# Graph attention: neighbour rows by DMA from stored scores, side work in PSUM banks of its own, features in single steps in the free output bank

## Chip, cores and metric

The kernel runs on one core of one Trainium2 chip. The metric is the device time of one execution in microseconds, the median of three runs. TensorE is called PE, VectorE DVE, ScalarE ACT, GpSimd POOL and SyncE, which issues most DMAs, SP.

## What is computed

Four steps follow each other on `x` (4 graphs of 512 rows and 512 columns): graph attention, a routed feed-forward step, a latent cross attention and a gated feed-forward step. The change lies in the first. For every graph it runs two layers of this, with 8 heads of 64 columns, on `ctx_512` as features; the adjacency is the layer norm of `x`, so the mask is dense:

```python
feat = jnp.einsum('nf,hfo->hno', x, W)
attn_self = jnp.einsum('hno,ho->hn', feat, a_self)
attn_neigh = jnp.einsum('hno,ho->hn', feat, a_neigh)
e = attn_self[:, :, None] + attn_neigh[:, None, :]
e = jax.nn.leaky_relu(e, 0.2) + MASK_VAL * (1.0 - adj)[None, :, :]
alpha = jax.nn.softmax(e, axis=-1)
out = jnp.einsum('hnm,hmo->hno', alpha, feat) + b[:, None, :]
out = jax.nn.elu(jnp.transpose(out, (1, 0, 2)).reshape(out.shape[1], -1))
```

## The kernel before

`gat_step` works through 8 segments, each one layer of one graph, in the order `SEGMENTS` = (layer 0, graph 0), (0, 1), (1, 0), (1, 1), (0, 2), (0, 3), (1, 2), (1, 3). A segment has 32 tiles. A tile is 128 rows of one head against all 512 neighbours; four tiles are a head, eight tiles a pair of heads. So there are 256 tiles, 64 heads and 32 pairs, all counted from 0. Every engine has one list of instructions that it executes in order, written out by a loop over steps `i`; what belongs to tile `i` and to its pair is put at fixed distances (`CHUNKS`, `ROWS`, `BACK`, `INVERSE`, `DIVIDE`, `LOW_EXP`), counted in steps from the first tile of the pair.

A tile takes this way. ACT adds self and neighbour term and applies the leaky ReLU in one Prelu (line 412): its input is a PSUM bank `neigh_ps` that holds the neighbour terms of the head in every partition, its bias the self term of each row. DVE adds the mask and takes the row maximum (line 570). ACT takes Exp with the sum (line 418). PE turns the tile in four pieces into a bank of `turn_ps` (line 325), DVE copies it to `probs_t` (line 517), four steps after line 570 of the same tile (`LAG`). When a pair has its eight tiles, PE multiplies with the features in four chunks at steps 9, 11, 13 and 15 into `out_ps` (line 336, `attend`). The reciprocals of the sums are widened by POOL (line 243), turned by PE (`rows`) and copied by ACT (line 428); DVE divides (line 523); ACT (line 433) and POOL (lines 227 to 231) do the ELU.

Beside the tiles stands side work. `neighbour` (line 307) turns a column of neighbour terms, broadcast, for each head: four pieces on PE. `self_terms` (line 285) makes self and neighbour terms of the next segment at step 14, with the nodes as stationary operand: 4 products for layer 0, 16 for layer 1, each stored by the profile as two instructions. `feature` (line 296) makes the features of the next segment, 128 rows at a time, at steps 17, 20, 23 and 26, with four chunks each for layer 1 and one for layer 0; DVE adds the bias (line 509). `vector` makes the attention vectors of a layer, `latent` (line 317) is a product for a later step, `back` turns outputs of layer 1 for `x`. All of this, the neighbour turnings excepted, takes its turn in the same two `turn_ps` banks as the tiles: `begin` waits until DVE has emptied the use two places before. The mask of the next graph is made by DVE in 17 steps (lines 461 to 478), one in each of 17 consecutive tiles.

POOL has a second task: the butterflies of the down weights (line 623) and their scaling (line 628), in four quarters, a few steps after each ELU. SP loads and stores them: `butterflies.store` waits for POOL and then for its own store to land, `butterflies.load` fetches the next quarter, 1 MB and a broadcast scale. In SP's list they stand behind the store and load of the latent product, and nothing else of this step is behind them:

```python
for n in range(LATENTS):
    store_latent(n)
    if n + 1 < LATENTS:
        load_latent(n + 1)
    if n in (1, 2, 4):
        butterflies.store(sp, n // 2)
        butterflies.load(sp, n // 2 + 1)
```

At the start SP loads the four graphs of `x`, the weights of layer 1, the first latent operands and the 4 MB `ffn_w1` of the routed step one after the other.

Of the kernel before, what the change touches and what calls it, by code (L numbers as in the profile page):

```python
# [26 lines left out]
P = 128  # L27
# [45 lines left out]
def gat_step(nc, sem, d, x_res, ident, ident_ready, ffn_w1, ffn_loaded):  # L73

    with ExitStack() as ctx:
# [20 lines left out]
        self_neigh = sb("g_self_neigh", [P, 2, NT, 2 * GH])  # L96
        NE = 5
# [11 lines left out]
        neigh_ps = [ps(f"g_neigh_ps{i}", [P, N]) for i in range(2)]  # L109
# [4 lines left out]
        x_loaded = [sem(f"g_x_loaded{b}") for b in range(B)]  # L114
        v_loaded, w_loaded = [sem("g_v0_loaded"), sem("g_v1_loaded")], [sem("g_w0_loaded"), sem("g_w1_loaded")]
        bias_loaded, ctx_loaded = sem("g_bias_loaded"), [sem(f"g_ctx_loaded{b}") for b in range(B)]
        q_loaded = sem("g_q_loaded")
        q_stored = [sem("g_q_stored0"), sem("g_q_stored1")]
        stats_done, var_done = sem("g_stats_done"), sem("g_var_done")
        var_ready, std_done, rstd_done = sem("g_var_ready"), sem("g_std_done"), sem("g_rstd_done")  # L120
        mask_step, neigh_filled = sem("g_mask_step"), sem("g_neigh_filled")
# [11 lines left out]
        MASK_AT = (None, 12, 98, 130)  # L133
        LAG = NT
        CHUNKS, ROWS, BACK = (9, 11, 13, 15), 14, 24
        INVERSE, ROW_COPY, DIVIDE, LOW_EXP = 12, 17, 18, 19
        STEPS = TILES + BACK + LAG + 1

        def extras(i):
            segment, step = i // SEG, i % SEG  # L140
            found = []
            if i == 5:
                found.append(("vector", 1))
            pair = (i - ROWS) // PT
            if (i - ROWS) % PT == 0 and 0 <= pair < PAIRS:
                found.append(("rows", pair))
            pair = (i - BACK) // PT
            if (i - BACK) % PT == 0 and 0 <= pair < PAIRS and SEGMENTS[pair // GP][0] == 1:
                found.append(("back", pair))
            if step == 6 and i < TILES:  # L150
                found.append(("latent", segment))
            if segment + 1 < len(SEGMENTS):
                if step == 14:
                    found.append(("self", segment + 1))
                if step in (17, 20, 23, 26):
                    found.append(("feature", segment + 1, (step - 17) // 3))
            return found

        order = [("vector", 0), ("self", 0)] + [("feature", 0, t) for t in range(NT)]
        for i in range(STEPS):  # L160
            order += ([("tile", i)] if i < TILES else []) + extras(i)
# [14 lines left out]
        def _(sp):  # L176
            def load_x(b):
                sp.dma_start(x_res[:, b * NT:(b + 1) * NT, :], d["x"][b].rearrange("(t p) c -> p t c", p=P)
                             ).then_inc(x_loaded[b], 16)

            def load_context(g):
                if g >= 2:
                    sp.wait_ge(turned, use_of["feature", SEGMENTS.index((0, g - 2)), NT - 1] + 1)
                sp.dma_start(ctx_t[:, g % 2, :], d["ctx_t"][g]).then_inc(ctx_loaded[g], 16)

            def load_latent(n):
                if n:
                    sp.wait_ge(turned, use_of["latent", n - 1] + 1)
# [4 lines left out]
            def store_latent(n):  # L193
                sp.wait_ge(turn_free, freed("latent", n))
# [27 lines left out]
        def _(pool):  # L222
# [16 lines left out]
            for pair in range(PAIRS):  # L239
                pool.wait_ge(rsum_ready, pair + 1)  # L240
                if pair:
                    pool.wait_ge(turned, use_of["rows", pair - 1] + 1)
# [8 lines left out]
        def _(pe):  # L251
            def begin(u):
                if u >= 2 and order[u - 2][0] == "rows":
                    pe.wait_ge(rows_copied, order[u - 2][1] + 1)
                elif u >= 2:
                    pe.wait_ge(turn_free, freed_by[u - 1])
                return turn_ps[u % 2]

            def vector(layer):
                out = begin(use_of["vector", layer])  # L260
                pe.wait_ge(v_loaded[layer], 16 * (2 - layer))
# [5 lines left out]
                last.then_inc(turned, 1)  # L267

            def source(segment, c, t):
                layer, graph = SEGMENTS[segment]  # L270
                at = slice(t * P, (t + 1) * P)
                return ctx_t[:, graph % 2, at] if layer == 0 else hidden_t[:, graph % 2, c, at]

            def self_terms(segment):
                layer, graph = SEGMENTS[segment]
                out = begin(use_of["self", segment])
                pe.wait_ge(turn_free, freed("vector", layer))
                if layer == 0:
                    pe.wait_ge(ctx_loaded[graph], 16)
                else:  # L280
                    pe.wait_ge(elu_ready, GP * (SEGMENTS.index((0, graph)) + 1))
                chunks = (1, KD)[layer]
                for t in range(NT):
                    for c in range(chunks):
                        last = pe.matmul(out[:, t * 2 * GH:(t + 1) * 2 * GH], source(segment, c, t),
                                         vectors[layer][:, c, :], start=(c == 0), stop=(c == chunks - 1))
                last.then_inc(turned, 1)

            def feature(segment, t):
                layer, graph = SEGMENTS[segment]  # L290
                out = begin(use_of["feature", segment, t])
                if t == 0:
                    pe.wait_ge(w_loaded[layer], 16)
                chunks = (1, KD)[layer]
                for c in range(chunks):
                    last = pe.matmul(out[:, :], source(segment, c, t), weights[layer][:, c, :],
                                     start=(c == 0), stop=(c == chunks - 1))
                last.then_inc(turned, 1)

            def neighbour(head):  # L300
                segment, h = head // GH, head % GH
                if h == 0:
                    pe.wait_ge(turn_free, freed("self", segment))
                if head >= 2:
                    pe.wait_ge(relu_ready, NT * (head - 1))
                for t in range(NT):
                    last = pe.transpose(neigh_ps[head % 2][:, t * P:(t + 1) * P],  # L307
                                        self_neigh[:, segment % 2, t, GH + h:GH + h + 1].to_broadcast([P, P]),
                                        ident[:, :])
                last.then_inc(neigh_filled, 1)  # L310

            def latent(n):
                out = begin(use_of["latent", n])
# [5 lines left out]
                last.then_inc(turned, 1)  # L319
# [1674 lines left out]
```

## Time and profile before

| | us |
|---|---|
| median of three runs (2162.9, 2168.17, 2167.84) | 2167.84 |
| the profiled execution | 2163.3 |
| its span, first to last instruction | 2161.5 |
| tiles of the graph attention, first Prelu to last | 20.46 to 559.20 |
| PE busy in the span | 1934.9 (90%) |
| DVE busy | 1327.6 (61%) |
| ACT busy | 983.9 (46%) |
| POOL busy | 830.5 (38%) |

The shares are averages over four steps with different limits. Busy times of PE are modelled from pipelined matmuls, so two that overlap are best measured from start to start. An idle time in the profile is put down to what ended it.

### The profile page before, as it was taken

To read this page: it belongs to the slowest core of one execution; us is meant where nothing else is said; L and a number is where in the kernel's file an instruction comes from. 1 tells how busy PE (TensorE), PEld (TensorE's weight loads), DVE (VectorE), ACT (ScalarE), POOL (GpSimd) and SP (SyncE) were. 2 spreads that over 40 slices of the span, in tenths; PEclk is the share of its full clock that TensorE was granted. 3 is DMA by queue.
4 is the path that set the end of the run, shared out by engine and by line. 5 is a ranking of instruction groups with operands and counts; after the bars stand their busy time and mean duration, and the time that the engine had idled before them with its cause. 6 is when DMAs were issued, how large, how long until landed. Compare 5 with 4: busy or idle time off the path is not lost. (4 is left out here: it accounts for less than half of the span.)

```text
span 2161.5 us, 25745 instructions
## 1 busy us (share of the span) xinstructions
PE 1934.9 (90%) x9052; PEld 1404.0 (65%) x9052; DVE 1327.6 (61%) x2709; ACT 983.9 (46%) x2082; POOL 830.5 (38%) x556
## 2 busy tenths in 40 slices
PE   5899788999569579989999999999679999999998
PEld 4455444454246357768888888888447777777776
DVE  6966787667650457667777777777553443343334
ACT  4767566667461145555555555555232212122121
POOL 0445454555400034455565565556102222232222
PEclk7999988999879689999999999999889999999999
DMA  7001010010250255545555555552100010000002
GB/s 263 18 13 53 1 53 13 23 44 2 86 202 0 105 141 173 158 142 162 161 154 148 143 162 146 144 161 82 62 0 30 15 30 15 30 30 15 30 1 78
DMA packets 73582, 177.54 MB, mean 82 GB/s; under 512 B 8304, under 2 KB 34160, under 8 KB 67696
## 3 DMA queue, kind: packets, MB, share of 16 engines
q1 hardware_dynamic: 70656, 166.13, 25.8%
q10 hardware_dynamic: 2800, 9.77, 1.3%
q8 instruction: 74, 1.21, 0.2%
q14 instruction: 52, 0.43, 0.1%
HBM read 98.80 MB, written 26.74 MB: 58 GB/s over the span
## 5 line engine op out<-in xcount | busy, mean ns | idle before, releaser
L1185 POOL TENSOR_SCALAR x_expo<-x_expo,x_rsums 128x512 f32<-128x512 f32 x256 | 400.6, 1573 | 349.6 <-DVE x_rsums L1429 348.7
L1335 ACT ACTIVATE x_expo<-x_score_ps,x_neg_max 128x512 f32<-128x512 f32 x256 | 176.5, 689 | 211.1 <-DVE x_neg_max L1424 211.1
L1638 POOL TENSOR_TENSOR f_z_low<-f_z,f_z_high 128x512 fp32r<-128x512 f32 x64 | 83.5, 1304 | 454.9 <-ACT f_z_high L1765 454.9
L418 ACT ACTIVATE g_expo<-g_expo,g_neg_max 128x512 f32<-128x512 f32 x256 | 184.1, 719 | 119.5 <-DVE g_neg_max L570 119.0
L1840 DVE SCALAR_TENSOR_TENSOR f_z<-f_up_ps,f_scale_now,f_silu 128x512 f32<-128x512 f32 x64 | 48.0, 750 | 302.5 <-PE f_up_ps L1689 294.1
L325 PEld LDWEIGHTS g_turn_ps<-ident,g_expo 128*128 128x128 f32 x1024 | 118.0, 148 | 166.9 <-DVE g_probs_t L517 106.7
L1475 DVE TENSOR_TENSOR x_probs_low<-x_turn_ps,x_probs_high 128x512 fp32r<-128x512 f32 x256 | 176.5, 690 | 63.3 <-ACT x_probs_high L1368 62.6
L325 PE MATMUL g_turn_ps<-ident,g_expo 128*128 128x128 f32 x1024 | 172.7, 296 | 37.8 <-DVE g_probs_t L517 33.6
L1272 PE MATMUL x_out_ps<-x_o_now,x_latent_high 128*128 128x512 f32 x512 | 193.0, 418 | 4.3 <-DVE x_res L1489 2.3
L1424 DVE TENSOR_REDUCE x_neg_max<-x_score_ps 128x1 f32<-128x512 f32 x256 | 169.8, 685 | 40.0 <-PE x_score_ps L1198 38.3
L1847 DVE TENSOR_TENSOR x_res<-x_res,f_down_ps 128x512 f32<-128x512 f32 x256 | 171.9, 685 | 29.1 <-PE f_down_ps L1700 28.7
L570 DVE CUSTOM_DVE_ANT_0 g_expo<-g_relu_ps,g_mask 128x512 f32<-128x512 f32 x256 | 174.3, 681 | 11.4 <-ACT g_relu_ps L412 11.4
L517 DVE COPY g_probs_t<-g_turn_ps 128x512 f32<-128x512 f32 x256 | 173.7, 679 | 2.5 <-PE g_turn_ps L325 2.3
L412 ACT ACTIVATE g_relu_ps<-g_neigh_ps,g_self_neigh 128x512 f32<-128x512 f32 x256 | 165.7, 647 | 9.5 <-PE g_neigh_ps L307 9.5
L1368 ACT ACTIVATE x_probs_high<-x_turn_ps 128x512 fp32r<-128x512 f32 x256 | 153.4, 599 | 7.6 <-PE x_turn_ps L1257 2.9
L1761 ACT ACTIVATE f_silu<-f_gate_ps,f_scale_now 128x512 f32<-128x512 f32 x64 | 44.1, 690 | 247.4 <-PE f_gate_ps L1689 247.4
L336 PE MATMUL g_out_ps<-g_probs_t,g_feat 128*64 128x512 f32 x512 | 146.7, 655 | 0.8 <-DVE g_probs_t L517 0.8
L1198 PE MATMUL x_score_ps<-x_k_stack,x_q_stack 128*128 128x512 f32 x512 | 141.0, 396 | 1.8 <-ACT x_expo L1335 1.8
L1257 PEld LDWEIGHTS x_turn_ps<-ident,x_expo 128*128 128x128 f32 x1024 | 121.8, 143 | 24.4 <-issue 9.5
L1257 PE MATMUL x_turn_ps<-ident,x_expo 128*128 128x128 f32 x1024 | 136.1, 277 | 0.5 <-POOL x_expo L1185 0.4
L243 POOL COPY g_rsum_wide<-g_rsums 128x512 f32<-128x512 f32 x32 | 19.6, 611 | 302.7 <-DVE g_rsums L535 302.7
L1700 PE MATMUL f_down_ps<-f_w_low,f_z_high 128*128 128x512 f32 x256 | 108.1, 422 | 18.7 <-DVE x_res L1847 12.4
(211 smaller groups left out, 4234.3 us busy)
## 6 DMA issues: line engine op xcount, KB each, us to landing
x_k_stack<-x_k_made SPq DMA_DIRECT2D x128, 256.0 KB, 4.8
x_o_now<-o_split SPq DMA_DIRECT2D x24, 1024.0 KB, 5.1
x_q_stack<-x_q_made SPq DMA_DIRECT2D x128, 128.0 KB, 2.4
x_w_now<-w_split SPq DMA_DIRECT2D x24, 640.0 KB, 4.1
o_split<-x_o_now SPq DMA_DIRECT2D x8, 1024.0 KB, 8.2
f_raw<-in_up_gate SPq DMA_DIRECT2D x16, 512.0 KB, 3.8
w_split<-x_w_now SPq DMA_DIRECT2D x8, 640.0 KB, 5.0
x_res<-in_x SPq DMA_DIRECT2D x4, 1024.0 KB, 15.1
```

The costliest lines, as they stand in the source:

```text
L325: last = pe.transpose(out[:, c * P:(c + 1) * P], expo[:, i % NE, c * P:(c + 1) * P], ident[:, :])
L412: act.activation(relu_ps[i % 2][:, :], neigh_ps[head % 2][:, :], ACT.Prelu, bias=self_neigh[:, segment % 2, t, head % GH:head % GH + 1], a ...
L418: act.activation(expo[:, n % NE, :], expo[:, n % NE, :], ACT.Exp, bias=neg_max[:, n % 8:n % 8 + 1], scale=-1.0, accum_out=sums[:, n // PT ...
L517: dve.tensor_copy(probs_t[:, pair % 2, a, :, t * P:(t + 1) * P], source[:, :].rearrange("p (k n) -> p k n", k=NT)).then_inc(turn_free, 1)
L570: dve.tensor_tensor_reduce(expo[:, i % NE, :], relu_ps[i % 2][:, :], mask[:, SEGMENTS[segment][1] % 2, i % NT, :], -1.0, BIG, ALU.add, ALU ...
L1185: pool.tensor_scalar(expo[:, n % NE, :], expo[:, n % NE, :], rsums[:, n % 8:n % 8 + 1], None, ALU.mult).then_inc(probs_ready, 1)
L1257: last = pe.transpose(turn_ps[n % 2][:, c * P:(c + 1) * P], expo[:, n % NE, c * P:(c + 1) * P], ident[:, :])
L1272: last = pe.matmul(out_ps[:, :], latent_split[v][:, (2 * m + a) % LS, t * P:(t + 1) * P], o_now[:, m % 2, w, a, :], start=(a == 0 and n == 0),
L1335: act.activation(expo[:, n % NE, :], score_ps[n % 2][:, :], ACT.Exp, bias=neg_max[:, n % 8:n % 8 + 1], accum_out=sums[:, n % 8:n % 8 + 1]) ...
L1424: dve.tensor_reduce(neg_max[:, n % 8:n % 8 + 1], score_ps[n % 2][:, :], AX.X, ALU.max, negate=True).then_inc(max_ready, 1)
L1475: dve.tensor_tensor(probs_split[LOW][:, head % 2, :, at], turn_ps[n % 2][:, :].rearrange("p (k n) -> p k n", k=NT), probs_split[HIGH][:, h ...
L1847: dve.tensor_tensor(x_res[:, b * NT + t, :], x_res[:, b * NT + t, :], down_ps[t % 2][:, :], ALU.add).then_inc(down_free, 1)
```

## The change

The scores of a segment are now made with the attention vectors as stationary operand, so that they come out as 16 rows of 512 (`scores`). DVE copies them to `rows_made`, SP stores them to DRAM (`store_scores`), and for each head SP loads its row into all 128 partitions of one of four `neigh` buffers in SBUF (`load_neighbours`), three heads ahead. The Prelu reads that buffer. The self terms are turned back to columns (`cols`). The neighbour turnings are gone, and their two PSUM banks, now `side_ps`, take all side work, in an order of its own; `turn_ps` is left to the tiles, and DVE empties the side banks five steps later (`SIDE_LAG`). The features of the next segment are made in single chunks at steps 10, 12, 14 and 14 of each pair, in the output bank that the pair does not use, and copied at step 18. The mask steps of graphs 2 and 3 are spread over 30 tiles. SP's list is written out by steps; the butterflies stand in it at steps 63, 119 and 175, followed by the neighbour loads of the next steps. The loads of graphs 1 to 3 of `x` stand behind the first scores and four neighbour loads and share one semaphore, the first six loads of ACT's queue share another, and `ffn_w1` is loaded in the routed step. Some lines move by a step (`BACK`, `DIVIDE`, `LOW_EXP`, `latent`). Of `scores`, `cols` and `feature` only the new form is shown.

```diff
-        self_neigh = sb("g_self_neigh", [P, 2, NT, 2 * GH])
-        NE = 5
+        self_cols = sb("g_self_cols", [P, 2, NT, GH])
+        rows_made = sb("g_rows_made", [2 * GH, N])
+        NR, NE = 4, 5
+        neigh = sb("g_neigh", [P, NR, N])
...
-        neigh_ps = [ps(f"g_neigh_ps{i}", [P, N]) for i in range(2)]
+        side_ps = [ps(f"g_side_ps{i}", [P, N]) for i in range(2)]
...
-        MASK_AT = (None, 12, 98, 130)
-        CHUNKS, ROWS, BACK = (9, 11, 13, 15), 14, 24
-        INVERSE, ROW_COPY, DIVIDE, LOW_EXP = 12, 17, 18, 19
+        LAG, SIDE_LAG = NT, 5
+        CHUNKS, ROWS, BACK = (9, 11, 13, 15), 14, 25
+        FEATURE_CHUNKS, FEATURE_COPY = (10, 12, 14, 14), 18
+        INVERSE, ROW_COPY, DIVIDE, LOW_EXP = 12, 17, 19, 20
+        SELF, COLS, LATENT = 15, 23, 3
+
+        def mask_at(graph, n):
+            return 12 + n if graph == 1 else 97 + 32 * (graph - 2) + n * 30 // MASK_STEPS
+
+        def pair_at(i, at):
+            pair = (i - at) // PT
+            return pair if (i - at) % PT == 0 and 0 <= pair < PAIRS else None
+
+        def feature_at(i, at):
+            pair = pair_at(i, at)
+            return (pair // GP + 1, pair % GP) if pair is not None and pair // GP + 1 < len(SEGMENTS) else None
...
+            def store_scores(segment):
+                sp.wait_ge(side_free, freed("scores", segment))
+                sp.dma_start(d["score_rows"][segment], rows_made[:, :]).then_inc(scores_stored, 16)
+
+            def load_neighbours(head):
+                if head >= NR:
+                    sp.wait_ge(relu_ready, NT * (head - NR + 1))
+                sp.wait_ge(scores_stored, 16 * (head // GH + 1))
+                sp.dma_start(neigh[:, head % NR, :], d["score_rows"][head // GH, GH + head % GH].partition_broadcast(P)
+                             ).then_inc(neigh_loaded[head % NR], 16)
...
             load_x(0)
+            store_scores(0)
+            for head in range(NR):
+                load_neighbours(head)
             load_context(1)
             load_x(1)
             sp.dma_start(weights[1][:, :, :], d["W1"]).then_inc(w_loaded[1], 16)
             load_x(2)
             load_x(3)
             load_latent(0)
-            sp.dma_start(ffn_w1[:, :, :], d["ffn_w1"]).then_inc(ffn_loaded, 16)
             load_context(2)
-            sp.wait_ge(turned, use_of["vector", 1] + 1)
+            sp.wait_ge(side_filled, use_of["vector", 1] + 1)
             butterflies.load(sp, 0)
-            load_context(3)
-            for n in range(LATENTS):
-                store_latent(n)
-                if n + 1 < LATENTS:
-                    load_latent(n + 1)
-                if n in (1, 2, 4):
-                    butterflies.store(sp, n // 2)
-                    butterflies.load(sp, n // 2 + 1)
+            for i in range(NT, TILES):
+                segment, step = i // SEG, i % SEG
+                if step == SELF + 5 and segment + 1 < len(SEGMENTS):
+                    store_scores(segment + 1)
+                if i % NT == 0 and i // NT + NR - 1 < HEADS:
+                    load_neighbours(i // NT + NR - 1)
+                if i == SEG + SELF:
+                    load_context(3)
+                if step == LATENT + 6:
+                    store_latent(segment)
+                    if segment + 1 < LATENTS:
+                        load_latent(segment + 1)
+                if i - 7 in (PT * SPREAD, 2 * PT * SPREAD, 3 * PT * SPREAD):
+                    s = (i - 7) // (PT * SPREAD) - 1
+                    butterflies.store(sp, s)
+                    butterflies.load(sp, s + 1)
             butterflies.store(sp, B - 1)
...
+            def scores(segment):
                 layer, graph = SEGMENTS[segment]
+                out = begin("scores", segment)
+                pe.wait_ge(side_free, freed("vector", layer))
+                if layer == 0 and graph:
+                    pe.wait_ge(ctx_loaded[graph - 1], 16)
+                elif layer:
                     pe.wait_ge(elu_ready, GP * (SEGMENTS.index((0, graph)) + 1))
                 chunks = (1, KD)[layer]
+                for c in range(chunks):
+                    source = ctx_t[:, graph % 2, :] if layer == 0 else hidden_t[:, graph % 2, c, :]
+                    last = pe.matmul(out[0:2 * GH, :], vectors[layer][:, c, :], source,
+                                     start=(c == 0), stop=(c == chunks - 1))
+                last.then_inc(side_filled, 1)
+
+            def cols(segment):
+                out = begin("cols", segment)
+                pe.wait_ge(side_free, freed("scores", segment))
                 for t in range(NT):
+                    last = pe.transpose(out[:, t * GH:(t + 1) * GH], rows_made[0:GH, t * P:(t + 1) * P],
+                                        ident[0:GH, 0:GH])
+                last.then_inc(side_filled, 1)
+
+            def feature(segment, t, c):
                 layer, graph = SEGMENTS[segment]
+                pair = GP * (segment - 1) + t
+                at = slice(t * P, (t + 1) * P)
                 chunks = (1, KD)[layer]
...
+                if c == 0:
+                    if segment == 0:
+                        if t >= 2:
+                            pe.wait_ge(feature_ready, t - 1)
+                    elif pair:
+                        pe.wait_ge(divided, pair)
+                    elif segment:
+                        pe.wait_ge(feature_ready, NT)
+                    if layer == 0 and graph:
+                        pe.wait_ge(ctx_loaded[graph - 1], 16)
+                if layer == 1 and t == 0:
+                    pe.wait_ge(elu_ready, GP * SEGMENTS.index((0, graph)) + c + 1)
+                source = ctx_t[:, graph % 2, at] if layer == 0 else hidden_t[:, graph % 2, c, at]
+                last = pe.matmul(out_ps[(pair + 1) % 2][:, :], source, weights[layer][:, c, :],
+                                 start=(c == 0), stop=(c == chunks - 1))
+                if c == chunks - 1:
+                    last.then_inc(feature_filled, 1)
 
...
             def turn(i):
-                out = begin(use_of["tile", i])
+                if i >= 2:
+                    pe.wait_ge(turn_free, i - 1)
                 pe.wait_ge(exp_done, i + 1)
...
             def attend(pair, k):
                 segment, q = pair // GP, pair % GP
                 if k == 0:
-                    pe.wait_ge(turn_free, freed("tile", pair * PT + PT - 1))
+                    pe.wait_ge(turn_free, pair * PT + PT)
                     if pair >= 2:
                         pe.wait_ge(divided, pair - 1)
+                    pe.wait_ge(feature_ready, NT + min(pair, PAIRS - GP))
...
-                        act.wait_ge(turn_free, freed("self", segment))
+                        act.wait_ge(side_free, freed("cols", segment))
                     if t == 0:
-                        act.wait_ge(neigh_filled, head + 1)
+                        act.wait_ge(neigh_loaded[head % NR], 16 * (head // NR + 1))
...
-                    act.activation(relu_ps[i % 2][:, :], neigh_ps[head % 2][:, :], ACT.Prelu,
-                                   bias=self_neigh[:, segment % 2, t, head % GH:head % GH + 1], alpha=SLOPE
+                    act.activation(relu_ps[i % 2][:, :], neigh[:, head % NR, :], ACT.Prelu,
+                                   bias=self_cols[:, segment % 2, t, head % GH:head % GH + 1], alpha=SLOPE
...
-                if t % NT == 0:
-                    dve.wait_ge(x_loaded[t // NT], 16)
+                if t == 0:
+                    dve.wait_ge(x_loaded, 16)
+                if t == NT:
+                    dve.wait_ge(x_rest, 16 * (B - 1))
...
+            def scores_copy(segment):
+                source = filled("scores", segment)
+                if segment:
+                    dve.wait_ge(scores_stored, 16 * segment)
+                    dve.wait_ge(side_filled, use_of["cols", segment - 1] + 1)
+                dve.tensor_copy(rows_made[:, :], source[0:2 * GH, :]).then_inc(side_free, 1)
+
+            def cols_copy(segment):
+                source = filled("cols", segment)
+                dve.tensor_copy(self_cols[:, segment % 2, :, :], source[:, 0:NT * GH].rearrange(
+                    "p (t h) -> p t h", t=NT)).then_inc(side_free, 1)
 
...
             def feature_copy(segment, t):
-                source = filled("feature", segment, t)
+                pair = GP * (segment - 1) + t
...
+                dve.wait_ge(feature_filled, NT * segment + t + 1)
+                dve.tensor_tensor(feat[:, segment % 2, t, :], out_ps[(pair + 1) % 2][:, :],
+                                  bias[:, SEGMENTS[segment][0], :], ALU.add).then_inc(feature_ready, 1)
...
             variances(0, first)
             vector_copy(0)
+            scores_copy(0)
             inverse_roots(0, first)
             for step, t in mask_of(0):
                 step(t)
-            self_copy(0)
+            cols_copy(0)
             dve.wait_ge(mask_step, MASK_STEPS)
...
-            for i in range(STEPS + LAG):
+            for i in range(STEPS + SIDE_LAG):
                 if i < NT:
                     feature_copy(0, i)
-                elif 0 <= i - LAG < STEPS:
...
+                elif i - LAG < TILES:
+                    tile_copy(i - LAG)
...
             down_weights.load(sp, 1)
             down_weights.load(sp, 2)
+            sp.dma_start(ffn_w1[:, :, :], d["ffn_w1"]).then_inc(w1_loaded, 16)
             down_weights.store(sp, 0)
```

## Rows read from the trace of the kernel before

**Rows 1.** Busy time by engine in nine stretches; columns as in the first line.

```profile
core 0: us, PE busy (x) PEld busy (x) DVE busy (x) ACT busy (x) POOL busy (x), PEclk, DMA share, GB/s
0.00:20.46 20.46, 4.96 (x22) 4.78 (x23) 11.07 (x29) 1.49 (x2) 0.19 (x4) 1.00 0.90 326
20.46:93.01 72.55, 56.14 (x263) 35.02 (x262) 59.73 (x150) 48.83 (x103) 12.56 (x10) 0.84 0.29 107
93.01:159.47 66.46, 61.76 (x319) 33.16 (x318) 45.22 (x111) 46.31 (x106) 35.10 (x24) 0.97 0.07 22
159.47:228.11 68.64, 63.62 (x322) 35.01 (x321) 45.81 (x112) 46.39 (x105) 35.47 (x23) 0.95 0.15 42
228.11:301.24 73.13, 57.34 (x286) 31.57 (x285) 60.23 (x132) 47.32 (x106) 30.40 (x20) 0.88 0.00 1
301.24:373.56 72.32, 57.79 (x283) 31.23 (x282) 60.56 (x131) 47.39 (x107) 35.84 (x23) 0.86 0.17 49
373.56:440.54 66.98, 61.81 (x319) 33.49 (x318) 45.23 (x111) 46.31 (x106) 39.47 (x26) 0.97 0.16 43
440.54:509.83 69.29, 63.81 (x322) 35.78 (x321) 45.81 (x112) 46.39 (x105) 33.45 (x22) 0.95 0.03 10
509.83:560.48 50.65, 44.31 (x270) 24.75 (x269) 44.80 (x110) 46.07 (x106) 29.21 (x19) 1.00 0.08 23
```

**Rows 2.** Waits, 20.46 to 581.65: us in all, times, longest.

```profile
ACT g_expo L418 <- DVE g_neg_max L570: 119.0, 90, 4.6
...
DVE g_feat L509 <- PE g_turn_ps L296: 43.7, 18, 2.9
...
DVE g_head_out L523 <- PE g_out_ps L336: 31.8, 29, 2.9
```

**Rows 3.** Timeline of PE in segment 1: start, duration, instructions.

```profile
113.59 1.08 PE L336 MATMUL g_out_ps<-g_probs_t,g_feat 128*64 128x512 f32 x4
114.60 0.66 PE L325 MATMUL g_turn_ps<-ident,g_expo 128*128 128x128 f32 x4
...
131.31 3.70 PE L296 MATMUL g_turn_ps<-g_w,g_hidden_t 128*128 128x512 f32 x8
134.84 0.60 PE L325 MATMUL g_turn_ps<-ident,g_expo 128*128 128x128 f32 x4
135.28 0.60 PE L307 MATMUL g_neigh_ps<-ident,g_self_neigh 128*128 128x128 f32 x4
```

**Rows 4.** Groups by line, 20.46 to 581.65: busy us, mean ns, idle before.

```profile
L412 ACT ACTIVATE g_relu_ps<-g_neigh_ps,g_self_neigh 128x512 f32<-128x512 f32 x256 | 165.7, 647 | 9.5 <-PE g_neigh_ps L307 9.5
...
L433 ACT ACTIVATE g_low<-g_head_out 128x512 f32<-128x512 f32 x32 | 20.1, 628 | 31.5 <-DVE g_head_out L523 31.5
...
L428 ACT ACTIVATE g_low<-g_turn_ps 128x512 f32<-128x512 f32 x32 | 19.1, 597 | 24.7 <-PE g_turn_ps L346 18.6 <-POOL g_head_out L231 6.1
...
L461 DVE TENSOR_SCALAR g_mask<-x_res,g_mean_var,g_rstd 128x512 f32<-128x512 f32 x12 | 9.8, 813 | 0.0
```

**Rows 5.** Timeline of the start, DVE and PE.

```profile
26.65 1.28 DVE L440 BATCH_NORM_STATS2 g_stats<-x_res 128x6 f32<-128x512 f32 x2
...
40.55 7.01 PE L265 MATMUL g_turn_ps<-g_a_blocks,g_room 128*128 128x16 f32 x32 [1.27 <-DVE g_probs_t L517]
```

**Rows 6.** Timeline around tile 68, segment 2: ACT, POOL and SP.

```profile
166.09 0.66 ACT L412 ACTIVATE g_relu_ps<-g_neigh_ps,g_self_neigh 128x512 f32<-128x512 f32 x1
...
175.76 4.54 POOL L628 TENSOR_TENSOR g_room<-g_room,b_scale 128x2048 f32<-128x2048 f32 x1
...
180.32 0.58 SPq L609 DMA_DIRECT2D down_turned<-g_room  x1
185.66 0.56 SPq L604 DMA_DIRECT2D g_room<-in_down_t  x1
...
188.32 0.43 SPq L195 DMA_DIRECT2D q_latent<-g_q_latent  x1
```

**Rows 7.** DMA issues of 165 to 195: KB each, us to landing.

```profile
q_latent<-g_q_latent SPq DMA_DIRECT2D x1, 64.0 KB, 3.9
```

More of the change, by code:

```diff
@@ L143, in extras @@
                 found.append(("vector", 1))
[L144 to L150, printed above, removed]
-                found.append(("latent", segment))
[L152 to L156, printed above, removed]
-            return found
-        order = [("vector", 0), ("self", 0)] + [("feature", 0, t) for t in range(NT)]
-        for i in range(STEPS):
-            order += ([("tile", i)] if i < TILES else []) + extras(i)
+            if pair_at(i, ROWS) is not None:
+                found.append(("rows", pair_at(i, ROWS)))
+            if pair_at(i, BACK) is not None and SEGMENTS[pair_at(i, BACK) // GP][0] == 1:
+                found.append(("back", pair_at(i, BACK)))
+            if step == LATENT and segment < len(SEGMENTS):
+                found.append(("latent", segment))
+            if segment + 1 < len(SEGMENTS) and step in (SELF, COLS):
+                found.append(("scores" if step == SELF else "cols", segment + 1))
+            return found
+        order = [("vector", 0), ("scores", 0), ("cols", 0)] + [use for i in range(STEPS) for use in extras(i)]
         use_of = {use: u for u, use in enumerate(order)}
@@ L255, in begin @@
                 elif u >= 2:
-                    pe.wait_ge(turn_free, freed_by[u - 1])
-                return turn_ps[u % 2]
+                    pe.wait_ge(side_free, freed_by[u - 1])
+                return side_ps[u % 2]
             def vector(layer):
-                out = begin(use_of["vector", layer])
-                pe.wait_ge(v_loaded[layer], 16 * (2 - layer))
+                out = begin("vector", layer)
+                pe.wait_ge(w_loaded[layer], (96, 32)[layer])
                 turned_w = (w0_turned, room)[layer]
@@ L292, in feature @@
-                if t == 0:
-                    pe.wait_ge(w_loaded[layer], 16)
+                pair = GP * (segment - 1) + t
+                at = slice(t * P, (t + 1) * P)
                 chunks = (1, KD)[layer]
[L295 to L310, printed above, removed]
+                if c >= chunks:
+                    return
@@ L342, in rows @@
             def rows(pair):
-                out = begin(use_of["rows", pair])
+                out = begin("rows", pair)
                 pe.wait_ge(wide_ready, pair + 1)
@@ L347, in rows @@
                                         ident[:, :])
-                last.then_inc(turned, 1)
+                last.then_inc(side_filled, 1)
             def back(pair):
-                out = begin(use_of["back", pair])
+                out = begin("back", pair)
                 pe.wait_ge(elu_ready, pair + 1)
@@ L355, in back @@
                                         ident[:, :])
[L356 removed]
+                last.then_inc(side_filled, 1)
             pe.wait_ge(ident_ready, 16)
             vector(0)
[L360 to L362 removed]
+            scores(0)
+            cols(0)
             for t in range(NT):
[L364 removed]
+                feature(0, t, 0)
             for i in range(STEPS):
                 if i < TILES:
[L367 to L368 removed]
@@ L369, in _ @@
                     turn(i)
                 for k, at in enumerate(CHUNKS):
-                    if (i - at) % PT == 0 and 0 <= (i - at) // PT < PAIRS:
-                        attend((i - at) // PT, k)
-                for kind, *which in extras(i):
+                    if pair_at(i, at) is not None:
+                        attend(pair_at(i, at), k)
+                for c, at in enumerate(FEATURE_CHUNKS):
+                    if feature_at(i, at):
+                        feature(*feature_at(i, at), c)
@@ L374, in _ @@
+                for kind, which in extras(i):
                     if kind == "vector":
-                        vector(*which)
+                        vector(which)
                     elif kind == "rows":
-                        rows(*which)
+                        rows(which)
                     elif kind == "back":
-                        back(*which)
-                    elif kind == "self":
-                        self_terms(*which)
-                    elif kind == "latent":
-                        latent(*which)
+                        back(which)
+                    elif kind == "scores":
+                        scores(which)
+                    elif kind == "cols":
+                        cols(which)
```

197 lines of the change are left out of this document (85 added, 112 removed).

## Prediction

> **What bounds the kernel now.** I read the stretches of the graph attention first, each from the first Prelu of one segment to that of the next [rows 1]. Its tiles run from 20.46 to 560.48, 540 of 2161.5 us, and after them only one load changes, so these stretches are what counts. No engine is full there: in the last one, which prepares no next segment, 32 tiles take 50.65 us with ACT at 46.07. Where a layer-1 segment is prepared they take 66.46, 68.64, 66.98 and 69.29, with DVE at 45 and ACT at 46: 16 to 19 us more than the last stretch, with hardly more work on either. Where a mask is prepared they take 73.13 and 72.32, DVE at 60. Then I read the waits [rows 2]. ACT's Exp waits 119.0 us for DVE; DVE waits for PE in its turn: 43.7 us for features, 31.8 for attention outputs. So the three engines go in lockstep, and what breaks the step is PE work in one piece, in the same two banks (`turn_ps`) as the tiles. Four feature chunks start at 131.31 and the next turning at 134.84: 3.53 us, 0.88 a chunk. A turning packed closely takes 0.44 (134.84 to 135.28), an attend 1.01 (113.59 to 114.60) [rows 3].
>
> **Removed and moved.** Neighbour turnings: 8 a segment at 0.44 are 3.5 us of PE, most of it beside other work. Self terms become scores: for layer 1 four chunks of 512 columns, as many as one feature, so 3.53 us (layer 0: 0.88), and eight-row turnings that I bound between 0 and 0.44 each group; the piece is as large as before and now has two banks of its own. Features go from four pieces of 3.53 us to sixteen of 0.88 beside the attends, at most two in a step, in the output bank that is free until the next pair. Per pair PE then has 8 turnings, 4 attends, 4 chunks and the rows: 8 x 0.44 + 4 x 1.01 + 4 x 0.88 + 0.44 = 11.5 us. A turning waits for DVE's copy two tiles before, and DVE needs it two iterations later, so a step of 2.7 us (turning, two chunks, rows) is absorbed and scores of 3.53 are not.
>
> **Stretches that prepare layer 1, worked from both sides.** Upwards: the last stretch is 12.66 us a pair [rows 1]. Added are 8 Prelus that read SBUF instead of PSUM. No row has that operation; the nearest are a copy from PSUM at 597 ns and an Exp from SBUF at 628 [rows 4], so 31 ns each, 0.25 us a pair (bounds 0 and twice that, since Prelu at 647 from PSUM is itself 50 above the copy [rows 4]; I take 31, the one pair of rows that differs mainly in the source). The feature copy existed before, but not in the last stretch: about 0.4 us of it shows. So 13.3 a pair, 53.2, plus scores 3.5 and some 0.8 for the latent product: 57.5. Downwards: 66.46 less the feature waits of some 10 us, which is what 43.7 comes to in the four such stretches, and 2 to 3 of the others: 54. I take 56 each: 224 against 271.4, a gain of 47 (bounds 62 each, if PE keeps the idle share it has, gain 23; 53 each, gain 59).
>
> The Trainium skill speaks against the SBUF source ("VectorE: DVE Perf Modes", section on the TRN2 errata): its table has a fixed 224 cycles for ScalarE from SBUF to SBUF and 172 from PSUM to SBUF. At that table's 1.2 GHz this is an estimate of 43 ns, 11 us over 256 Prelus where the rows give 8; by it the forecast would be 3 us later. The rows agree in sign.
>
> **Mask stretches.** Seventeen steps of about 0.8 us (L461 at 813 ns is one of four kinds [rows 4]) are spread over 30 tiles instead of 17 in a row. They stay on DVE and DVE is late there, so 13 us remain: 53 + 13 - 1 = 65 each against 73.13 and 72.32. Gain 15.5 (6 to 24; some will still meet a POOL operation and wait for it).
>
> **Start.** Here the change takes. `vector(0)` waits for six loads instead of two, DVE copies the scores ahead of the mask: some 2 us (bounds 0 and 3). The three other loads of x now follow a store, its landing and four broadcasts in SP's queue: about 5.25 MB from 17 us on, at the 326 GB/s of the first row [rows 1] 16 us, so 33 us, where statistics first ran at 26.65 [rows 5] and would now at 29. That is 4 us more. In return the 7.01 us of `vector(1)` [rows 5] no longer wait for a turning bank, and the latent product precedes them: 2 to 3 us back; the rest of the stretch gains 1. Net -3 (-8 to +3). The last stretch: 0 (+-2), its Prelus against its neighbour turnings. The tail (divide and BACK one step later): -0.5. The 4 MB of the routed step's weights, once loaded in the shade of the start, now load inside that step, in whose first part nothing but its own loads uses the queue: -0.5 (-3 to 0).
>
> Sum so far: 47 + 15.5 - 3 + 0 - 1 = 58.5 us gained.
>
> **The wait that is added.** The neighbour loads stand in SP's one list, and SP executes it in order. At i = 63, 119 and 175 stands `butterflies.store`: SP waits until POOL has scaled its quarter of the down weights, then until the store has landed, then issues 1 MB and the scale. The next line is the load of head 19, 33 or 47, needed by ACT at tile 76, 132 or 188; heads up to 18 are loaded by then. In the trace of before the same chain can be timed: Prelu of tile 68 at 166.09; POOL waits for that pair's sums, does elu, a butterfly and the scaling, which ends at 175.76 + 4.54 = 180.30, 14.2 us later [rows 6]. Nothing in POOL's list changes. Store issued at 180.32, load at 185.66, the next item of the list, `store_latent`, at 188.32 [rows 6]. It landed 3.9 us later, behind that megabyte [rows 7]: 192.2. A broadcast of 256 KB in its place lands about 0.7 us after that, 12.6 us past POOL's end. So tile 76 starts 14.2 + 12.6 = 26.8 us after tile 68 instead of 13.3: 13.5 us, in which ACT, DVE and PE stand still. Before, nothing urgent was queued behind that store. Three times 13.5 are 40.5; POOL's chain is 1 us longer for the middle one, where it met a mask; and restarting PE costs perhaps 1 us each (0 to 2: granted clocks of 0.84 to 1.00 in [rows 1] show what a broken rhythm costs). Together 44.5 us (36 to 50).
>
> **The sum.** 58.5 - 44.5 = 14 us: 2163.3, the profiled execution (its span of 2161.5 and 1.8 around it), becomes 2149. The three runs of before lie at 2162.9, 2167.84 and 2168.17, so the median is up to 4.5 us above the profiled one; I put 2151.
>
> **Rivals.** (a) The stalls do not bite: POOL, with less waiting ahead of it, ends well before tile 76, or the store lands at once. For it: the tile loop only needs 13 us of cover. Against it: the chain is POOL's own work and two transfers, and a faster tile loop reaches tile 76 earlier, not later. It gives 2163 - 58 = 2105 (12%). (b) Slower: the tile loop does not come apart. PE may still start a turning only after DVE's copy two tiles before, and if the four stretches gain only 23 and the masks 6, the rest -6, the gain is 23 and the stalls of 44.5 outweigh it: 2163 + 21 = 2184. It decides from the point at which the loop gains less than 44 us, that is, from stretches above 59 us. For it: PE's work a pair, 11.5, is close to ACT's, so there is little to catch up with. 21%. (c) Gain and stalls cancel, within 6.5 us of before: 19%. (d) That the broadcasts themselves are late everywhere I leave at 2%, within (b): each is issued three heads, some 18 us, ahead, and even behind a megabyte a transfer landed in 3.9 us [rows 7].
>
> **How the numbers follow.** The forecast, gain with three stalls, has 48%; its own range is 2128 to 2156. With (a) 12%, (b) 21% and (c) 19%: faster by over 0.3% 60%, within 0.3% (6.5 us, about what a measurement of this kernel can tell) 19%, slower 21%. The range takes in most of (b) and of the unknown costs and leaves out (a) and the far end of (b): 2116 to 2182.
>
> **What would show each step.** Three gaps of 10 us or more on ACT, at the Prelu of tiles 76, 132 and 188, with a DMA into `g_neigh` as releaser, and SP waiting for POOL's scaling just before: the stalls. The stretches that prepare layer 1 at 56 us without their gap, and DVE's wait for features near 0: the decoupling. Prelu at 0.68 us: the SBUF source. Statistics resumed at about 33 us on a load of x: the start. The prediction is wrong if head 19 lands before tile 75 ends, or if the stretch without a gap is still above 60 us.

## The result, and the profile after

The changed kernel takes 2131.13 us (median of 4 runs) against 2165.37: a ratio of 0.9842, interval 0.9811 to 0.9872, 34 us less. Forecast was 14 less. The measured time lies inside the stated range of 2116 to 2182; the gain is more than twice the one forecast. The profiled execution has a span of 2129.0 against 2161.5, 32.5 less, and the steps below are made against that.

The same stretches as in [rows 1], from the first Prelu of one segment to that of the next, in the view of busy time by engine of the kernel after (same columns):

```profile
23.83:95.47 71.64, 52.51 (x218) 32.07 (x220) 59.29 (x148) 49.61 (x102) 12.44 (x10) 0.70 0.36 121
95.47:149.91 54.44, 50.84 (x262) 24.90 (x259) 46.13 (x113) 47.08 (x107) 32.22 (x22) 1.00 0.19 57
149.91:222.76 72.85, 57.69 (x271) 27.73 (x269) 46.34 (x113) 47.07 (x106) 35.80 (x23) 0.91 0.23 69
222.76:282.07 59.31, 49.38 (x262) 24.72 (x262) 58.57 (x133) 48.00 (x105) 33.00 (x22) 1.00 0.13 39
282.07:353.23 71.16, 48.09 (x248) 23.92 (x249) 59.84 (x132) 47.92 (x107) 35.30 (x23) 0.90 0.27 78
353.23:420.31 67.08, 50.55 (x252) 24.50 (x251) 45.81 (x113) 46.83 (x107) 38.10 (x24) 0.91 0.26 75
420.31:480.13 59.82, 56.37 (x273) 27.40 (x273) 45.78 (x113) 47.00 (x106) 32.72 (x22) 0.98 0.17 48
480.13:532.08 51.95, 44.64 (x250) 23.53 (x249) 45.91 (x112) 46.62 (x104) 32.44 (x21) 1.00 0.16 47
532.08:551.65 19.57, 10.75 (x56) 4.95 (x56) 6.60 (x12) 3.46 (x9) 11.46 (x9) 0.83 0.00 0
```

In the fourth row DVE is busy for 58.57 of 59.31 us: that stretch, 73.13 before, is now as long as DVE's own work. The third, fifth and sixth are far longer than their neighbours of the same kind, with no more work in them. The view of waits, 18 to 560, says why:

```profile
DVE g_expo L620 <- ACT g_relu_ps L452: 75.7, 27, 12.8
ACT g_expo L458 <- DVE g_neg_max L620: 47.9, 65, 7.6
ACT g_relu_ps L452 <- DMA g_neigh<-score_rows: 41.8, 3, 15.1
ACT g_low L468 <- PE g_side_ps L386: 38.2, 18, 3.7
...
DVE g_stats L482 <- DMA x_res<-in_x: 6.9, 1, 6.9
```

ACT's Exp waits 47.9 for DVE where it waited 119.0 [rows 2]; DVE's waits for features and attention outputs are gone from the list. New are three waits of ACT for a neighbour row, 41.8 us in all, and one of DVE for x, 6.9 at the start. ACT's wait for the widened reciprocals (`rows`) has doubled, from 18.6 [rows 4] to 38.2. The timeline of ACT at the first of the three, and of POOL and SP behind it:

```profile
171.34 0.68 ACT L452 ACTIVATE g_relu_ps<-g_neigh,g_self_cols 128x512 f32<-128x512 f32 x1
...
185.57 0.69 ACT L452 ACTIVATE g_relu_ps<-g_neigh,g_self_cols 128x512 f32<-128x512 f32 x1 [12.82 <-DMA g_neigh<-score_rows]
...
168.01 4.53 POOL L680 TENSOR_TENSOR g_room<-g_room,b_scale 128x2048 f32<-128x2048 f32 x1
...
172.56 0.59 SPq L661 DMA_DIRECT2D down_turned<-g_room  x1
177.92 0.57 SPq L656 DMA_DIRECT2D g_room<-in_down_t  x1
178.53 2.14 SPq L657 DMA_DIRECT2D b_scale<-in_L_ffn_Wscale_dp  x1
180.77 1.33 SPq L216 DMA_DIRECT2D g_neigh<-score_rows  x3
```

The two Prelus are tiles 75 and 76. POOL ends its scaling at 172.54, SP stores, waits, loads, and only at 180.77 issues the row that tile 76 needs; tile 76 starts 13.0 us after POOL's end (forecast 12.6). The other two waits, at tiles 132 and 188, are 15.10 and 13.91 us.

### The profile page after: what moved, and what is told of

Same layout as the page of the kernel before. It is cut to its first block and busy times, and to the rows that moved or that the text cites. A ratio compares the mean times of both kernels' runs of the same rounds, so it can differ in the third digit from the quotient of the medians.

```text
span 2129.0 us, 25212 instructions
## 1 busy us (share of the span) xinstructions
PE 1877.9 (88%) x8708; PEld 1349.0 (63%) x8708; DVE 1328.1 (62%) x2717; ACT 988.2 (46%) x2082; POOL 829.7 (39%) x556
## 5 line engine op out<-in xcount | busy, mean ns | idle before, releaser
L458 ACT ACTIVATE g_expo<-g_expo,g_neg_max 128x512 f32<-128x512 f32 x256 | 182.7, 713 | 48.4 <-DVE g_neg_max L620 47.9
L452 ACT ACTIVATE g_relu_ps<-g_neigh,g_self_cols 128x512 f32<-128x512 f32 x256 | 172.5, 674 | 54.7 <-DMA g_neigh<-score_rows 41.8
L1477 DVE TENSOR_REDUCE x_neg_max<-x_score_ps 128x1 f32<-128x512 f32 x256 | 169.8, 685 | 38.8 <-PE x_score_ps L1251 37.4
L1814 ACT ACTIVATE f_silu<-f_gate_ps,f_scale_now 128x512 f32<-128x512 f32 x64 | 44.1, 689 | 248.5 <-PE f_gate_ps L1742 248.5
L1753 PE MATMUL f_down_ps<-f_w_low,f_z_high 128*128 128x512 f32 x256 | 108.0, 422 | 19.0 <-DVE x_res L1900 12.9
```

What stands on the lines that cost most here:

```text
L458: act.activation(expo[:, n % NE, :], expo[:, n % NE, :], ACT.Exp, bias=neg_max[:, n % 8:n % 8 + 1], scale=-1.0, accum_out=sums[:, n // PT ...
L1753: last = pe.matmul(down_ps[t % 2][:, :], z_split[w][:, b % 2, t * P:(t + 1) * P], split[m][:, i, 2 * KD * P:WCOLS], start=(n == 0), stop=( ...
```

## Experiments

All are made from the kernel after, except e4. Each is timed beside the kernel before.

**e1_store_later: are the three gaps the order of SP's list?**

```diff
-                if i - 7 in (PT * SPREAD, 2 * PT * SPREAD, 3 * PT * SPREAD):
-                    s = (i - 7) // (PT * SPREAD) - 1
+                if i - 21 in (PT * SPREAD, 2 * PT * SPREAD, 3 * PT * SPREAD):
+                    s = (i - 21) // (PT * SPREAD) - 1
```

> The changed kernel with one number moved: the butterflies stand in SP's list at steps 77, 133 and 189 instead of 63, 119 and 175, behind the loads of the heads that tiles 76 to 91, 132 to 147 and 188 to 203 need. If the three gaps come from the order of SP's list, ACT's wait for g_neigh (41.8 us in three times) goes to near 0 and the time falls by 38 to 44 us, to about 2090. Rival, the broadcasts themselves are late because a megabyte of butterflies is under way: the gaps only move to other tiles and the time stays within 10 us of 2131.

Measured: 2091.66 us, ratio 0.966 (0.9646 to 0.9675), 39.5 less than the kernel after. The wait for `g_neigh` is not in its list of waits any more; the three stretches take 58.2, 63.0 and 53.1. The megabyte still moves at the same time (SP issues its store at 172.28 and the next load at 178.26, where the kernel after has 172.56 and 177.92), so the broadcasts are not late by themselves: it was the order. These are the two mask stretches of e1, which show what they take without a stall:

```profile
207.85:267.16 59.31, 49.40 (x262) 24.74 (x262) 58.56 (x133) 48.01 (x106) 33.02 (x22) 1.00 0.16 48
267.16:330.15 62.99, 47.53 (x248) 24.18 (x249) 60.80 (x132) 48.03 (x107) 35.41 (x23) 0.95 0.27 79
```

**e2_mask_in_a_row and e4_before_mask_spread: did spreading the mask steps make those stretches shorter?** e2 takes the spreading out of the kernel after, e4 puts it alone into the kernel before.

```diff
-            return 12 + n if graph == 1 else 97 + 32 * (graph - 2) + n * 30 // MASK_STEPS
+            return (None, 12, 98, 130)[graph] + n
```

> The changed kernel with the masks of graphs 2 and 3 made in 17 consecutive tiles again, as before the change. The stretches with a mask gained 13.8 and 16.9 us without their stall, where 8 each was forecast. If the gain comes from spreading the steps into DVE's idle time, they lose 6 to 14 us each and the time rises by 12 to 28 us, to 2143 to 2159. Rival, it comes from the side work leaving the banks of the tiles: the time rises by 4 us at most.

> The kernel before with only the masks of graphs 2 and 3 spread over 30 tiles. If spreading alone fills DVE's idle time, the two stretches of 73.13 and 72.32 us lose 6 to 14 us each and the time falls from 2165 to between 2138 and 2153. Rival, spreading pays only where the side work no longer stands between the tiles: the time stays within 4 us of the kernel before.

Measured: e2 2133.20 us (0.9859, 0.9841 to 0.9876), 2 more than the kernel after; e4 2164.48 (0.9992, 0.9979 to 1.0005), no change. The spreading is worth next to nothing in either kernel: in e2 the two mask stretches take 2.4 us and some 3 us longer, and the whole kernel 2. This is the first mask stretch of e2, masks in a row, by busy time:

```profile
223.32:284.99 61.67, 51.74 (x262) 25.80 (x262) 59.16 (x133) 48.09 (x106) 33.24 (x22) 0.94 0.13 37
```

DVE is busy for 59.16 of 61.67. Wherever the steps stand, DVE fills the stretch, once nothing else stops it.

**e5_side_work_in_line, e8_side_copies_at_four and e9_in_line_copies_at_four: what are banks of their own worth?** e5 adds waits on PE, so that side work and tiles follow each other as if they shared two banks (`in_line` is called at the head of `begin` and, in `turn`, before the wait for Exp).

```diff
+            line = [use for i in range(STEPS) for use in ([("tile", i)] if i < TILES else []) + extras(i)]
...
+            def in_line(*use):
...
+                kind, which = line[place[use] - 2]
+                if kind == "tile":
+                    pe.wait_ge(turn_free, which + 1)
+                elif kind == "rows":
+                    pe.wait_ge(rows_copied, which + 1)
+                else:
+                    pe.wait_ge(side_free, freed(kind, which))
```

> The changed kernel with waits added on PE, so that rows, scores, cols, latent, back and vector stand in one line with the tiles as before: each use waits until the use two places ahead of it has been emptied, whichever banks they have. Features stay in single chunks in the output bank. If banks of their own were what the stretches gained by, this gives back 20 to 44 us, to 2151 to 2175. Rival, it was the size of the feature pieces: 10 us at most, to 2141.

Measured: 2184.57 us (1.0084, 1.0054 to 1.0114), 53 more than the kernel after, outside both expectations, and its last stretch takes 59.7 us to the last Prelu, where the kernel before took 49.4. So the added line was worse than the old one: DVE empties the side banks five steps behind, before it was four. e8 sets that lag to four alone, e9 has the lag of four and the line.

```diff
-        LAG, SIDE_LAG = NT, 5
+        LAG, SIDE_LAG = NT, 4
```

> The changed kernel with SIDE_LAG 4: DVE empties the side banks four steps behind instead of five. It is the control for the next run. If the lag of five is only slack, the time stays within 4 us of 2131; if DVE then meets side work that PE has just begun, it rises by 5 to 15 us.

> Side work in one line with the tiles, as in e5_side_work_in_line, but with DVE emptying it four steps behind, as in the kernel before. In e5 the last stretch took 59.7 us, 10 more than in the kernel before, so the lag of five made the line worse than it was there. If sharing the line is what the kernel before lost by, this still gives back 20 to 40 us against the control, mostly in the stretches with a mask; if e5 measured only the longer lag, it comes within 8 us of the control.

Measured: e8 2133.88 us (0.9847, 0.9831 to 0.9864), e9 2153.84 (0.994, 0.9925 to 0.9956): the line costs 20 us with the old lag. The first mask stretch, e8 first:

```profile
224.25:283.59 59.34, 49.84 (x263) 24.79 (x262) 58.53 (x133) 47.77 (x106) 32.99 (x22) 1.00 0.14 39
```

```profile
229.84:295.71 65.87, 55.07 (x268) 26.96 (x266) 57.99 (x133) 47.89 (x105) 33.71 (x23) 0.92 0.12 35
```

DVE does the same work, 58 us, in 65.87 instead of 59.34. The two mask stretches lose 6.5 and some 3 us, the first 3.6, the last 2.7, those that prepare layer 1 between -0.8 and 1.4 each, with their gaps taken off.

**e3_feature_in_one_piece: was it the size of the feature pieces?**

```diff
-        FEATURE_CHUNKS, FEATURE_COPY = (10, 12, 14, 14), 18
+        FEATURE_CHUNKS, FEATURE_COPY = (14, 14, 14, 14), 18
```

> The changed kernel with the four feature chunks of a pair all at step 14, in one piece of 3.53 us, still in the free output bank. If the size of the piece is what broke the rhythm, each of the 16 pieces for layer 1 costs about 2.3 us (43.7 us of waits before the change), and the time rises by 25 to 40 us, to 2156 to 2171. Rival, it was the bank that the piece shared with the tiles: the time rises by 8 us at most.

Measured: 2152.23 us (0.994, 0.9926 to 0.9955), 21 more, between the two. The stretches that prepare layer 0, where a piece is a single chunk, lose 3 to 4 us too, as much as the others: what they share is that the piece stands just ahead of the `rows` of step 14. Its waits name that:

```profile
ACT g_low L468 <- PE g_side_ps L386: 65.3, 29, 4.4
```

65.3 us where the kernel after has 38.2. The run therefore does not price the size by itself; the place ahead of `rows` is part of the 21.

**e11_turnings_put_back: what were the neighbour turnings worth on PE?**

```diff
+                if i % NT == NT - 1 and i // NT + 2 < HEADS:
+                    for c in range(NT):
+                        pe.transpose(turn_ps[i % 2][:, c * P:(c + 1) * P], ident[:, :], ident[:, :])
                 pe.wait_ge(exp_done, i + 1)
```

> The changed kernel with four turnings of the identity put on PE ahead of every fourth tile's turning, where the neighbour turnings stood: PE's 62 x 0.44 us of work come back, into a bank that the tile's own turning then overwrites, and nothing waits for them. One bank order costs 20 us (e9 against e8) and one piece 21 (e3), of a gain of some 75 in the stretches without the gaps. If PE's time is what the rest is, the time rises by 10 to 27 us, to 2141 to 2158. Rival, as forecast, these turnings lie beside other work: 5 us at most.

Measured: 2136.86 us (0.9875, 0.9859 to 0.9892), 6 more than the kernel after, close to the rival's 5: of 27 us of PE work some 21 lay beside other work.

**e6_x_first and e7_store_later_x_first: the start, and both moves together.**

```diff
             load_x(0)
+            sp.wait_ge(w_loaded[0], 96)
+            for b in range(1, B):
+                load_x(b)
             store_scores(0)
...
-            load_x(1)
...
-            load_x(2)
-            load_x(3)
```

e7 has this edit and that of e1.

> The changed kernel with the loads of graphs 1 to 3 of x in SP's list ahead of the first scores, once ACT's six loads have landed. If the wait of DVE's statistics for x (6.95 us) is a loss of its own, the time falls by 4 to 7 us, to 2124 to 2127. Rival, the 7 us of attention vectors on PE that follow set the end of the start anyway: the time stays within 2 us of 2131.

> Both moves in one kernel: butterflies at steps 77, 133 and 189, and the loads of x ahead of the first scores. If both mechanisms hold and do not touch each other, the gains add: 42 and 5 us, to about 2084, ahead of both kernels. Rival, the second gain is hidden: the time is that of the first move alone, about 2089.

Measured: e6 2122.78 us (0.9797, 0.9777 to 0.9818), 8.4 less than the kernel after and more than the 4 to 7 expected; e7 2081.46 (0.9609, 0.9589 to 0.9629), 49.7 less, where the single gains add to 47.9. The wait for x was a loss of its own: the first stretch falls from 71.6 to 64.2 us, while its first Prelu comes 1.3 us later (25.09 against 23.83). That is 6.2 us by the start of the second segment, about the wait of 6.9; where the rest of the 8.4 comes from no run tells apart. The granted clock does not set this stretch: it takes 64.2 us at a mean of 0.95 in e6 and at 0.80 in e7.

**e10_rows_ahead: what comes late next.** In e7 the longest wait of ACT for PE is this one:

```profile
ACT g_low L468 <- PE g_side_ps L386: 34.6, 17, 2.7
```

e10 is e7 with the rows one step earlier:

```diff
-        CHUNKS, ROWS, BACK = (9, 11, 13, 15), 14, 25
+        CHUNKS, ROWS, BACK = (9, 11, 13, 15), 13, 25
```

> e7_store_later_x_first with the rows turned at step 13, ahead of the two feature chunks of step 14. ACT's copy of the rows waits 34.6 us for PE in e7, in 17 of 32 pairs, behind those chunks. If that wait is what comes late now, it falls below 12 us and the time by 10 to 22 us, to 2060 to 2071. Rival, PE is full in the four stretches that prepare layer 1 and the wait only moves: within 5 us of 2081.

Measured: 2069.96 us, ratio 0.9556 (0.954 to 0.9572), 11.5 less than e7 and 95 to 97 us less than the kernel before. ACT's wait for the rows falls to 3.3 us; what leads ACT's waits in e10 is DVE again, with 58.8 us in 79 waits for the row maximum.

## Why the prediction was right and wrong

Gains are positive. The third column takes the stretches of the kernel after and puts each stall down with the length of its gap; the fourth takes the stretches of e1, which has no stalls, and puts down as stalls the difference of the two spans, 2129.0 against 2091.6.

| step | forecast, us | gaps taken off, us | by e1, us |
|---|---|---|---|
| four stretches that prepare layer 1 | +47 | +44.1 | +48.6 |
| two mask stretches | +15.5 | +30.7 | +23.2 |
| start | -3 | -2.5 | -3.5 |
| last stretch | 0 | -1.3 | -1.3 |
| three stalls | -44.5 | -42.6 | -37.4 |
| tail, routed step and what follows | -1 | +4.1 | +2.9 |
| sum | +14 | +32.5 | +32.5 |

A gap is here counted by what it exceeds the usual 1.32 us between two Prelus: 171.34 to 185.57 is 14.23, less 1.32 is 12.9; the others are 15.7 and 14.0. Taken off the stretches that hold them, they leave the four at 54.44, 59.95, 53.08 and 59.82, and the mask stretches at 59.31 and 55.46. The last figure cannot be the time of that stretch without its stall, as DVE is busy for 59.84 us in it; e1 has 62.99. (The 16.9 us in the expectation of e2 rest on the same figure.) So the fourth column is the one to go by: the masks gained 7.7 us more than forecast, the stalls cost 7.1 less, and the tail with what follows is 3.9 better.

**The step that failed is "13 us remain: 53 + 13 - 1 = 65 each"** for the mask stretches. It added the mask's price to the time of a stretch without a mask, 53. But in those 53 us DVE works for only 45 to 46 [rows 1 has 45 for such a stretch], and the mask runs on DVE. Its steps fill that idle time: 46 + 13 = 59. Without stalls the two stretches take 59.31 and 62.99, with DVE busy for 58.56 and 60.80 (e1). The forecast said itself that DVE is late there, and then counted as if it were idle as often as elsewhere. This term is 7.7 of the 18.5 us by which the sum missed. The steps need not be spread for it, as e2 and e4 show. What kept DVE from filling its time before was in part the side work in the tiles' line: e9 against e8 puts 6.5 and some 3 us of the two stretches back.

**The price of the stalls failed too, in the words "in which ACT, DVE and PE stand still"**, for the stall at tile 132. Its gap is the longest, 17.00 us, but its stretch lost only 8.2 (71.16 against 62.99 in e1), where the other two lost 14.6 and 13.9. DVE did not stand still in it: it was busy for 7.49 of the 17.00 us, against 3.10 of 14.23 and 3.21 of 15.33 in the other two. The longest piece is a mask step beside POOL's scaling, which lasted from 286.15 to 290.72:

```profile
287.48 3.52 DVE L503 TENSOR_SCALAR g_mask<-x_res,g_mean_var,g_rstd 128x512 f32<-128x512 f32 x1
```

The same operation takes 0.54 us at 304.85, with POOL idle. In e1 it takes 3.52 us as well, again beside the scaling, but there ACT's Exp waits 3.85 us behind it; in the kernel after it lay in the stall. That the scaling holds it up is read from this overlap, and no run moved the scaling. The three stalls cost 37.4 us by the spans, 39.5 by the medians of e1, where 44.5 was forecast: 5 to 7 us of the miss.

**The stalls held** in place and cause: SP's list behind POOL's scaling, tiles 76, 132 and 188. The wait 12.6 us past POOL's end was 13.0. Rival (a), that they do not bite, is out; so is (d).

**The layer-1 stretches held**: 56 each was forecast; the mean is 56.8 with the gaps taken off and 55.7 in e1. The two that carry `back` are 5 to 6 us longer than the other two, which the forecast did not tell apart. One claim in their working did not hold: "a step of 2.7 us (turning, two chunks, rows) is absorbed". ACT's wait for the rows behind the two chunks doubled, and with the rows ahead of them the four stretches are 11.3 us shorter in e10 than in e7. So the sum held with this loss in it.

**The clock**: the granted clock rose with the change, from 0.88 and 0.86 in the two mask stretches [rows 1] to 1.00 and 0.95 in e1; the line of e9 takes the first from 1.00 to 0.92. In the kernel before, PE is busy for only 1.31 us between 244.35 and 248.41, and from there to 252.47 the mean granted clock is 0.54, mostly the lower of the two levels (1.2 GHz). The attend at 253.94 takes 1.86 us at a mean clock of 0.57, and DVE waits 2.01 us for it; the one at 242.83, at 2.4 GHz, took 1.08. So part of what the mask stretches gained may be PE at its higher level. No run changes the clock alone, and its share stays open.

**Prelu from SBUF**: forecast 0.68 us, measured in the groups by line:

```profile
L452 ACT ACTIVATE g_relu_ps<-g_neigh,g_self_cols 128x512 f32<-128x512 f32 x256 | 172.5, 674 | 54.7 <-DMA g_neigh<-score_rows 41.8 <-DVE g_self_cols L544 12.9
```

674 ns against 647 [rows 4], 27 more; the rows' 31 was close. The table of the Trainium skill ("VectorE: DVE Perf Modes", section on the TRN2 errata) gives an estimate of 43, in the same direction; its two columns are for results written to SBUF, where these Prelus write to a PSUM bank. The measurement decides.

**The start** came out as a sum, not in its parts, which is luck. Statistics resumed at 35.51 against 33, later than thought, and the first Prelu is 3.4 us late instead of 2; what follows made up for it. **The routed step** did not pay for the moved 4 MB: from the stage's end to the last instruction the kernel takes 1577.35 us against 1579.85, and the tail 19.57 against 21.17. No run takes these two apart, and from the stage's end on e1, e6, e7 and e10 take between 1574 and 1583 us, so the 2.5 is no more than runs differ by.

**What stays open**: in the stretches that prepare layer 1 or a mask the change gained 72 us without the stalls (48.6 and 23.2, by e1). The line of banks (20), the place and size of the feature pieces (21) and the neighbour turnings (6) were undone one at a time and come to 47; some 25 have no run of their own, and the clock may have a share in each. Features in one line with the tiles, as they were before, were not tried: the output bank they use now must be ready for the next pair, so the old steps do not fit.

## What to carry to other kernels

Price work that is moved onto an engine against that engine's busy time in the stretch, not against the stretch's length: the stretch cannot be shorter than the busy time, and idle time is filled first once the order lets it. Price a stall by a run without it and not by its gap: one engine's gap can hide another's work, here about 7 of 17 us. Before a load goes into a queue's list, read what stands ahead of it: a wait for another engine there is a wait for everyone who needs the load, and moving it fourteen steps was worth more than the whole change. When a stall is gone, read the waits again; the rows behind two feature chunks were the next, and cost one number.

## What was not expected of the hardware

Making an in-order engine's copy one step later cost some 30 us (e5 against e9, 2184.57 and 2153.84) when the next use had to wait for it, and nothing (e8 against the kernel after, 2133.88 and 2131.13) when the use had a bank of its own.

A mask step on DVE took 3.52 us while POOL scaled its weights, and 0.54 with POOL idle.
